# A fused adaptive-mixing and low-rank FFN kernel: W applied to unmixed x, the mixing matrix applied to the product

## What was changed

By associativity (A x) W = A (x W). The tile of x is transposed first, unmixed: a second load of x brings it as 32-partition blocks (`x_re`), and VectorE transposes those 32 x 32 blocks (`transpose_x`). High and low parts of xT are made by ScalarE and, from tile 4 on, by GpSimd. `product` now gives u = x W in PSUM; u is split into high (ScalarE) and low (VectorE), and `mix` multiplies the mixing matrix, itself now split into high and low, with u in three short-form products per half. GpSimd builds mixing matrices for two tiles per instruction, and the routing also works on two tiles at once. The order of features in W's transposes follows the new layout, and the first products are placed ahead of the conditioning network's end. The order of work on every engine is written anew. The diff's core:

```diff
-WARM = {"start": 9, "condT": 3, "h1": 2, "h2": 4, "att": 2, "ablk": 3, "y0": 4}
+WARM = {"start": 12, "condT": 2, "h1": 2}
...
+    x_q = x.rearrange("(t s) i (q e) -> t q i s e", s=SPT, q=DC)
...
+            def load_r(t):
+                wait_past(sp, xT_ok, t - RBUFS + 1)
+                for q in range(DC):
+                    sp.dma_start(x_re[q * CH:(q + 1) * CH, t % RBUFS], x_q[t, q]).then_inc(ld_r[t % RBUFS], 16)
...
         def _(pool):
+            def low_x(t):
+                pool.wait_ge(xT_h_ok, t + 1)
+                pool.tensor_tensor(xT_l[:, t % TBUFS], xT[:, t % 2], xT_h[:, t % TBUFS].bitcast(F32),
+                                   ALU.subtract).then_inc(xT_lp_ok, 1)
+
+            def low_matrices(p):
+
+                pool.wait_ge(ah_ok, p + 1)
+                pool.tensor_tensor(A_l[:, p % ABUFS].rearrange("p n t -> p (n t)"),
+                                   ablk[:].rearrange("p n s o -> p (n s o)"),
+                                   A_h[:, p % ABUFS].rearrange("p n t -> p (n t)").bitcast(F32),
+                                   ALU.subtract).then_inc(al_ok, 1)
...
+            for p in range(2, PAIRS):
+                pool.wait_ge(brow_ok, p - 1)
+                mixing_matrices(p)
+                if p < PAIRS - 1:
+                    pool.wait_ge(ablk_ok, p + 1)
+                    low_x(2 * p + 2)
+                    pool.wait_ge(xT_lp_ok, 2 * p)
+                    low_matrices(p)
+                    pool.wait_ge(al_ok, p + 1)
+                    low_x(2 * p + 3)
+                    pool.wait_ge(xT_lp_ok, 2 * p + 1)
...
         def _(pe):
-                for k in range(DC):
-                    last = pe.matmul(yT_bank(g, j)[:, k * P:(k + 1) * P], x_sb[:, j, k * P:(k + 1) * P], moving,
-                                     start=True, stop=True)
-                last.then_inc(yT_ps, 1)
...
+            def mix(t, h, bank):
+
+                pe.wait_ge(u_l_ok, 2 * t + h + 1)
+                pe.wait_ge(al_ok, t // 2 + 1)
+                a, n = t // 2 % ABUFS, t % 2
+                for m, (left, right) in enumerate(((A_h, u_h), (A_h, u_l), (A_l, u_h))):
+                    last = pe.matmul(banks[:, bank, 0:COLS[h]], left[:, a, n, :], right[:, t % UBUFS, h, 0:COLS[h]],
+                                     start=(m == 0), stop=(m == 2))
+                return last
...
+            product(0, 0)
...
+            product(0, 1)
+            product(1, 0)
...
+            product(1, 1)
...
+            product(2, 0)
...
+            for p in range(2, PAIRS - 1):
+                product(2 * p, 0)
+                core_pair(p - 2)
+                mix_first(2 * p - 2)
+                mix_first(2 * p - 1)
+                product(2 * p, 1)
+                mix_second(2 * p - 4)
+                tail(2 * p - 4)
+                product(2 * p + 1, 0)
+                mix_second(2 * p - 3)
+                tail(2 * p - 3)
+                product(2 * p + 1, 1)
+                z_transposes(p - 1)
...
         def _(act):
+            def high_u(t, h):
+                act.wait_ge(u_ps, 2 * t + h + 1)
+                wait_past(act, tail_ps, t - UBUFS + 1)
+                act.activation(u_h[:, t % UBUFS, h, 0:COLS[h]], u_ps_of(t, h), ACT.Copy).then_inc(u_h_ok, 1)
...
         def _(dve):
+            def transpose_x(t):
+
+                dve.wait_ge(ld_r[t % RBUFS], 16 * DC * (t // RBUFS + 1))
+                if t >= 2:
+                    dve.wait_ge(xT_h_ok, t - 1)
+                    wait_low_x(dve, t - 2)
+                dve.transpose(xT[:, t % 2].rearrange("p c (s i) -> p c s i", s=SPT),
+                              x_re[:, t % RBUFS].rearrange("p s (d c) -> p c s d", c=DC)).then_inc(xT_ok, 1)
...
+            def low_u(t, h):
+                dve.wait_ge(u_h_ok, 2 * t + h + 1)
+                low(u_l[:, t % UBUFS, h, 0:COLS[h]], u_ps_of(t, h), u_h[:, t % UBUFS, h, 0:COLS[h]]).then_inc(u_l_ok, 1)
```

More of the change, by code:

```diff
@@ L34, in adaln_ffn @@
     SK = SPT * KC
-    ABUFS = 4
[L36 to L44, removed]
+    assert E * R == P and O == DC * P and D % P == 0 and KO % P == 0 and TILES % 8 == 0 and BATCH == P
+    assert DC == SPT and CH == 32
+    HIGH, MIDDLE, LOW, BIAS = 0, 32, 64, 96
+    NBIAS = 5
+    XBUFS = 8
+    OBUFS = 8
+    RBUFS = 8
+    TBUFS = 4
+    UBUFS = 6
+    ABUFS = 4
+    x_t = x.rearrange("(t s) c d -> t (s c) d", s=SPT)
+    out_t = out.rearrange("(t s) c d -> t (s c) d", s=SPT)
+    x_q = x.rearrange("(t s) i (q e) -> t q i s e", s=SPT, q=DC)
     with ExitStack() as ctx:
@@ new lines, in adaln_ffn @@
+        x_sb = sb("x_sb", [P, XBUFS, D])
+        xT = sb("xT", [P, 2, DC, P])
+        xT_h = sb("xT_h", [P, TBUFS, DC, P], F32R)
+        xT_l = sb("xT_l", [P, TBUFS, DC, P], F32R)
+        u_h = sb("u_h", [P, UBUFS, 2, COLS[0]], F32R)
+        u_l = sb("u_l", [P, UBUFS, 2, COLS[0]], F32R)
+        small = sb("small", [P, 2, SM])
+        nmax = sb("nmax", [P, 2])
+        eprob = sb("eprob", [P, 2, E])
+        esum = sb("esum", [P, 2])
+        rinv = sb("rinv", [P, 2])
+        prob = sb("prob", [P, 2, E])
@@ L153, in acc @@
[L153 to L170, removed]
+        R1, U0 = 4, 5
@@ new lines, in adaln_ffn, with u_bank @@
+        w_banks = [banks[:, c] for c in range(OB)]
+        arT = banks[:, R1, 0:DC * SM]
+        kwrep_ps = banks[:, R1, 0:KO]
+        attcol_ps = banks[:, R1, 0:TILES * KC]
+        bwT = banks[0:2 * R, 3]
+        wsumT = banks[0:OB, 2, 0:P]
+        attm_ps = pz[0:SK, 0:TILES]
+        aggb_col_ps = pz[:, P:P + TILES]
+        aggb_row_ps = pz[0:TILES, 2 * P:3 * P]
+        wsum_bc = pz[:, 3 * P:3 * P + SM]
+        zT_ps_t = pz[:, 0:2 * P]
+        mT_ps_t = pz[0:BIAS, 2 * P:4 * P]
+        def u_bank(t, h):
+            return h if t == 1 else U0 + h
@@ L175, in adaln_ffn @@
         ld_ar, ld_bw, ld_bb = sem("ld_ar"), sem("ld_bw"), sem("ld_bb")
-        ld_wb = [sem(f"ld_wb{c}") for c in range(O // P)]
+        ld_wb = [sem(f"ld_wb{c}") for c in range(OB)]
         ld_cores = sem("ld_cores")
[L178 to L181, removed]
+        ld_x = [sem(f"ld_x{j}") for j in range(XBUFS)]
+        ld_r = [sem(f"ld_r{j}") for j in range(RBUFS)]
+        stored = [sem(f"stored{j}") for j in range(OBUFS)]
+        rows_back, tail_rows = sem("rows_back"), sem("tail_rows")
         one_set, zeros_set = sem("one_set"), sem("zeros_set")
@@ L205, in adaln_ffn, with wait_low_x @@
         core_h_ok, core_l_ok = sem("core_h_ok"), sem("core_l_ok")
[L207 to L211, removed]
+        xT_ok, xT_h_ok, xT_ld_ok, xT_lp_ok = sem("xT_ok"), sem("xT_h_ok"), sem("xT_ld_ok"), sem("xT_lp_ok")
+        u_ps, u_h_ok, u_l_ok, mix_ps = sem("u_ps"), sem("u_h_ok"), sem("u_l_ok"), sem("mix_ps")
+        small_ok, nmax_ok, eprob_ok, rinv_ok, prob_ok, z_ok = (
+            sem("small_ok"), sem("nmax_ok"), sem("eprob_ok"), sem("rinv_ok"), sem("prob_ok"), sem("z_ok"))
         zT_ps, zT_h_ok, zT_l_ok = sem("zT_ps"), sem("zT_h_ok"), sem("zT_l_ok")
-        mT_ps, mT_h_ok, mT_l_ok = sem("mT_ps"), sem("mT_h_ok"), sem("mT_l_ok")
-        brow_ok = sem("brow_ok")
+        mT_ps, mT_h_ok, mT_l_ok, brow_ok = sem("mT_ps"), sem("mT_h_ok"), sem("mT_l_ok"), sem("brow_ok")
         tail_ps, final_ok = sem("tail_ps"), sem("final_ok")
         block = ctx.enter_context(nc.Block())
-        def tile_of(g, j):
-            return g * GROUP + j
         def wait_past(eng, semaphore, n):
-            if not (isinstance(n, int) and n <= 0):
+            if n > 0:
                 eng.wait_ge(semaphore, n)
[L230 to L257, removed]
+        LOW_ON_DVE = (0, 2, 3)
+        def wait_low_x(eng, t):
+            if t in LOW_ON_DVE:
+                eng.wait_ge(xT_ld_ok, 2 * LOW_ON_DVE.index(t) + 2)
+            elif t == 1:
+                eng.wait_ge(xT_lp_ok, 1)
+            elif t >= 4:
+                eng.wait_ge(xT_lp_ok, t - 2)
         @block.sync
@@ L294, in _ @@
                              wsum_hl[:, part, :].bitcast(F32)).then_inc(tail_rows, 16)
[L295 to L300, removed]
+            for t in range(6, RBUFS):
+                load_r(t)
+            for t in range(2, XBUFS):
+                load_x(t)
+            for t in range(RBUFS, RBUFS + 3):
+                load_r(t)
+            for t in range(TILES):
+                if t == LAST:
@@ L316, in _ @@
-            run(sp, step)
-            for j in range(GROUP):
-                sp.wait_ge(stored[j], 16 * (GROUPS + (1 if j == GROUP - 1 else 0)))
+                        sp.wait_ge(final_ok, t + h + 1)
+                        sp.dma_start(out_t[t][:, cols], out_sb[:, t % OBUFS, cols]).then_inc(stored[t % OBUFS], 16)
+                else:
+                    sp.wait_ge(final_ok, t + 1)
+                    sp.dma_start(out_t[t], out_sb[:, t % OBUFS, :]).then_inc(stored[t % OBUFS], 16)
+                if t + XBUFS < TILES:
+                    load_x(t + XBUFS)
@@ L323, in _ @@
+                if t + RBUFS + 3 < TILES:
+                    load_r(t + RBUFS + 3)
```

(286 more changed lines are left out.)

564 lines of the change are left out of this document (201 added, 363 removed).

## What the kernel has to compute

```python
h = gelu(embedding @ W0 + b0); h = gelu(h @ W1 + b1)
att = softmax(h @ W2 + b2)                              # (128, 8)
agg_w = einsum('bk,koi->boi', att, weight[..., 0])      # a 32 x 32 mixing matrix per sample
agg_b = att @ bias_k
y = einsum('boi,bih->boh', agg_w, x) + agg_b[:, :, None]   # x: (128, 32, 512) f32
result = einsum('bsd,od->bso', y, W_base) + b_base         # 512 x 512
ax = einsum('bsd,rd->bsr', y, A_w)                         # R = 16
probs = softmax(einsum('bsd,ed->bse', y, router_w))        # E = 8
mixed = einsum('bseq,bse->bsq', einsum('bsr,erq->bseq', ax, cores), probs)
out = x + result + 2.0 * einsum('bsr,or->bso', mixed, B_w)
```

## Where the time went without the edit

| | before |
|---|---|
| time, median of 3 runs | 161.84 us (161.81 to 161.86) |
| the profiled execution's own time | 161.78 us |
| its span in the profile | 159.8 us |
| TensorE (PE) busy | 152.0 us, 95% of the span |
| VectorE (DVE) busy | 93.8 us, 59% |
| ScalarE (ACT) busy | 52.2 us, 33% |
| GpSimd (POOL) busy | 78.3 us, 49% |
| mean granted TensorE clock | 0.997 of full speed |
| moved by DMA | 18.48 MB, mean 116 GB/s |

### Its profile

The page is one execution under the profiler, slowest core; times in us unless marked ns, Lnnn a source line. Parts: engine busy times, 40 slices in busy tenths (PEclk is TensorE's granted clock), DMA queues, the critical chain, the costliest instruction groups (busy, mean ns, idle before and its releaser), DMA issues.

```text
span 159.8 us, 3579 instructions
## 1 busy us (share of the span) xinstructions
PE 152.0 (95%) x1227; PEld 148.6 (93%) x1227; DVE 93.8 (59%) x260; ACT 52.2 (33%) x155; POOL 78.3 (49%) x190
## 2 busy tenths in 40 slices
PE   6999999999999999999999999999999999999961
PEld 6778889999999999999999999999999999999950
DVE  2587375656574746555565748474655556474653
ACT  1657653141333333242314233332324131423210
POOL 7958888887556363636455654636363500010000
PEclk9999999999999999999999999999999999999998
DMA  3880332432416070705234251605261523030033
GB/s 58 270 289 0 80 100 104 140 128 91 174 66 201 4 259 4 236 27 185 82 93 173 88 178 47 217 4 198 67 211 56 189 74 135 2 120 11 1 135 131
DMA packets 11599, 18.48 MB, mean 116 GB/s; under 512 B 2179, under 2 KB 2947, under 8 KB 11582
## 3 DMA queue, kind: packets, MB, share of 16 engines
q1 hardware_dynamic: 10812, 18.12, 34.1%
q0 software_dynamic: 192, 0.13, 0.4%
q10 hardware_dynamic: 578, 0.01, 0.2%
HBM read 9.80 MB, written 8.39 MB: 114 GB/s over the span
## 4 chain that ended last, share of the span: by engine, by line
PE 87%; DVE 6%; ACT 2%; issue 2%; DVEq 0%; POOL 0%; POOLq 0%; ACTq 0%
PE pm L444 36%; PE pq L444 19%; PE px L424 17%; PE pm L472 3%; PE pz L454 2%; PE pq L480 2%; PE pq L472 1%; PE pz L459 1%; DVE WT_l L725 1%; PE pz L460 1%; PE px L444 1%; DVE yT_l L725 1%; ACT L658 1%; DVE out_sb L784 1%; PE pq L424 1%
## 5 line engine op out<-in xcount | busy, mean ns | idle before, releaser
L444 PE MATMUL pm<-WT_h,yT_h 128*128 128x256 f32 (+1 forms) x172 | 52.9, 307 | 0.3 <-DVE yT_l L725 0.3
L444 PE MATMUL pm<-WT_h,yT_l 128*128 128x256 f32 (+1 forms) x172 | 49.2, 286 | 0.0
L444 PE MATMUL pm<-WT_l,yT_h 128*128 128x256 f32 (+1 forms) x172 | 49.2, 286 | 0.0
L444 PEld LDWEIGHTS pm<-WT_h,yT_h 128*128 128x128 f32 x172 | 32.5, 189 | 0.5 <-issue 0.5
L424 PE MATMUL px<-ablk,x_sb 128*128 128x128 f32 x248 | 32.7, 275 | 0.1
L444 PEld LDWEIGHTS pm<-WT_l,yT_h 128*128 128x128 f32 x172 | 32.5, 189 | 0.0
L444 PEld LDWEIGHTS pm<-WT_h,yT_l 128*128 128x128 f32 x172 | 32.4, 188 | 0.0
L424 PEld LDWEIGHTS px<-ablk,x_sb 128*128 128x128 f32 x248 | 30.4, 191 | 0.3 <-DVE WT_l L725 0.3
L616 ACT ACTIVATE eprob<-small,nmax 128x8 f32<-128x8 f32 x32 | 9.6, 301 | 55.3 <-DVE nmax L740 55.3
L370 POOL TENSOR_TENSOR ablk<-term,bmask 128x128 f32<-128x128 f32 x31 | 12.4, 401 | 30.2 <-PE px L424 29.4
L444 PE MATMUL pq<-WT_h,yT_h 128*128 128x280 f32 (+1 forms) x80 | 24.6, 308 | 0.0
(11 more groups left out here) (146 smaller groups left out, 211.7 us busy)
## 6 DMA issues: line engine op xcount, KB each, us to landing
x_sb<-in_x_dram SPq DMA_DIRECT2D x32, 256.0 KB, 3.5
out_dram<-out_sb SPq DMA_DIRECT2D x31, 256.0 KB, 2.3
Wb_sb<-in_L_ffn_W_base_dram SPq DMA_DIRECT2D x4, 256.0 KB, 4.3
out_dram<-out_sb SPq DMA_DIRECT2D x2, 128.0 KB, 2.0
W_sb<-in_L_cond_W_dram SPq DMA_DIRECT2D x2, 64.0 KB, 2.9
cond_sb<-in_cond_dram SPq DMA_DIRECT2D x1, 64.0 KB, 2.4
Bw_sb<-in_L_ffn_B_w_dram POOLq DMA_DIRECT2D x2, 32.0 KB, 5.3
bias_rows<-aggb_hl SPq DMA_DIRECT2D x3, 16.0 KB, 2.2
```

The costliest lines, as they stand in the source:

```text
L444: last = pe.matmul(acc(t, half)[:, 0:COLS[half]], s[:, j % YBUFS, k, :], w[:, k, half, 0:COLS[half]], start=(k == 0 and n == 0), stop=(k = ...
```

## Timing with the edit

The kernel now needs 6.0% more time.

The changed kernel takes 171.52 us (171.29 to 172.08, 4 runs) against 161.84 us (161.81 to 161.86): 1.060 times as long, 95% interval 1.058 to 1.063. The forecast was 155.5 us.

What follows compares the result with a forecast made beforehand. TensorE was taken to bound the kernel from about 20 us on. From 161.8 us, less 3 for cheaper mixing and 3.7 in the head, plus 1 at the end, came about 156; predicted 155.5 us, range 151.5 to 161.

Steps and rivals of the forecast that it cites:

- TensorE bounds the steady stretch, and mixing on u in short form is a little cheaper: From about 20 us: 0.81 us of plain mixing becomes about 0.74 us; some 0.1 us a tile, about 3 us in all.
- VectorE and GpSimd stay under TensorE's pace: Per tile: VectorE from 2.9 to about 3.3 to 3.9 us, GpSimd from 2.4 to about 3.7, under TensorE's 4.2.
- the feared case of a slower engine: GpSimd's subtractions or transposes run half as long again; 4.6 us a tile, TensorE waits, kernel ends near 166 us.
- By 20.7 us I expect two more products done: Head: products run while attention and mixing matrices are made; two more products, 6 us, less three mixings owed, 2.3 us.
- the 3.7 us won in the head: Head, the larger part of the gain: about 3.7 us from products done earlier, less mixings still owed.
- waits in the new order may take or give a little: Whole kernel: caveat to the sum of about 156 us, with no size given for the waits.
- The longer way to the output, about 1 us: End of the kernel: the longer way from product to output costs perhaps 1 us.
- The strongest way to the slower side: GpSimd's subtractions or transposes half as long again: one engine takes 4.6 us a tile, TensorE waits, end near 166 us.

Runs made afterwards that it cites:

- the order mended on four engines: Changed kernel with x loads and W0 early, three instructions moved on ScalarE and VectorE, and GpSimd's second mixing matrices before tile 4's low x: 163.79 us.
- a reordering that gains nothing alone: Changed kernel with ScalarE's first matrix rounding, VectorE's sum of A and router rows, and tile 4's transpose moved earlier: 171.52 us.

## Review

### Why the prediction was wrong

The main cause of the slower time is the head: until tile 8's product TensorE idles 11.15 us where it idled 2.91, because SyncE, ScalarE, VectorE and GpSimd each work through a list in program order, and what TensorE needs next stands in those lists behind something that comes late. Putting the loads of x ahead of SyncE's wait for the bias rows, and nothing else, brought 171.52 us to 168.16; loading W0 earlier alone brought 170.04; these two together with three moved instructions on ScalarE and VectorE brought 164.14. So 7.4 us, three quarters of the 9.7 us lost, are a matter of order and not of the work that the change adds.

- **TensorE bounds the steady stretch, and mixing on u in short form is a little cheaper: right.** About 0.1 us a tile, 3 us in all, was expected; the figures it came from, 0.81 us for the old mixing and 0.74 for the new, give 0.07 us a tile, 2.2 us in all. A pair of tiles went from 8.66 to 8.37 us, 0.145 us a tile, and the 22 tiles between tile 8 and tile 30 gained 3.15 us. The mixing itself is near the 0.74 us that was priced, 0.39 us a tile for the wider half and 0.37 for the other. Part of the rest can be read from the traces: the first product slot behind a plain f32 matmul takes 0.20 to 0.21 us instead of 0.12 to 0.13, and a pair has four of these before and one after.
- **VectorE and GpSimd stay under TensorE's pace: right, narrowly for VectorE, whose size was added up wrongly.** 3.3 to 3.9 us a tile were expected of VectorE and 3.7 of GpSimd, under 4.2. The terms that were named for VectorE, 2.9 less 0.69 for a subtraction that goes, plus 0.87 for two that come and 0.7 to 1.4 for a transpose, give 3.8 to 4.5. In the steady stretch VectorE is busy 87.98 of 92.21 us, 4.0 us a tile, just above the range that was stated, and GpSimd 77.07 us, 3.5 us a tile. TensorE has no idle time there. The 512-column transpose took 1.106 us, inside the 0.7 to 1.4 expected. So the feared case of a slower engine that holds TensorE up all along did not come.
- **"By 20.7 us I expect two more products done": this step failed, and with it the 3.7 us won in the head.** At 20.7 us TensorE was halfway through the second half of tile 1's product; before, it had just finished tile 0's. That is less than one product more, and no mixing was done. Three products of 3.0 us by 20.7 us would have needed a start by 11.7 us and no break. The first product started at 13.17 us: TensorE waited 2.73 us for W0, which had been put behind half of W and the first x, and ran at half the full clock from 8 to 14.7 us. After that the four engines' lists made it wait: 1.79 us for a sum of router weights far down VectorE's list, 1.00 us for the first low part of a mixing matrix, 1.65 us for the low part of z, and more until 55 us. The step priced TensorE's slots alone, as if every input were there in time. What "waits in the new order may take or give a little" put at nothing is 8.24 us more of idle time in the head.
- **The longer way to the output, about 1 us: too small as a term.** From the start of tile 30's product to the end the kernel took 13.52 us and takes 20.10. Of these 6.58 us, 4.77 are busy time, in the main work put off (six tiles' second halves of the mixing and four tiles' first halves are still owed there), and 1.81 are idle. The work put off is no loss in itself, since it was not done in the head, but then the head ought to have been shorter by as much; it was 6.67 us longer.
- **The strongest way to the slower side was named wrongly.** A steady stretch at 4.6 us a tile was given as the danger; the loss came where the stretch is not steady.

Still open: with the order mended on four engines the kernel took 163.79 us, 2.0 us more than before. By its trace TensorE's idle time is 1.9 us more in the head and 1.8 us more in the end than before, and its busy time 1.4 us less. Shortening the end was not tried, so that its share of the rest is read from the trace and not shown by a run. The price of the half clock was not taken apart from the waits either. An estimate from the changed kernel's rows: three halves of products that ran wholly or in part at the lower clock took 2.36, 2.27 and 2.11 us where such halves took 1.62, 1.62 and 1.50 before, and three sets of transposes of W 2.59 us in all, start to next start, against 1.56, so some 3 us of TensorE's time in the head. How much of that reached the end is not shown. The kernel before ran 27 transposes of the identity to fill TensorE's waits and the changed one 16; putting them back was not tried.

### What to carry to other kernels

When a change replaces one tidy pipeline by a deeper one, price the head from every engine's program order, not from the busiest engine's slots: for each in-order list, the transfer queue too, ask what its first late entry is and what stands behind it. A load that waits for nothing belongs ahead of a transfer that waits for a result. And a reordering that gains nothing alone (here 171.52 us with and without it) is not refuted by that: with two others, which took away the waits in front of it, the three gained 7.4 us where their single gains add up to 4.9.

### What the runs showed of the hardware

**A VectorE instruction with two inputs from SBUF ended only when GpSimd's subtraction beside it had ended.** The product for z, 256 columns, took 0.42 us at its first run in the head, at 35.37 us, and 1.5 us in the steady stretch. Timeline of both engines after:

```profile
71.91 1.29 POOL L299 TENSOR_TENSOR xT_l<-xT,xT_h 128x512 fp32r<-128x512 f32 x1
71.97 1.51 DVE L770 TENSOR_TENSOR z<-small,prob 128x256 f32<-128x256 f32 x1
73.26 0.47 POOL L336 CAST tail_s<-bias_rows 3x256 fp32r<-3x256 f32 x1
```

It starts just behind GpSimd's subtraction and ends 0.28 us after it; with GpSimd idle, at 160.85 us, it took 0.43 us. The Trainium skill, "SBUF — State Buffer", section "SBUF: two separate sides", says that VectorE and GpSimd share a pair of ports as an exclusive lock for the whole instruction, for a VectorE instruction with two SBUF inputs too where GpSimd's reads SBUF; the trace agrees, 1.51 against 0.43 us. The subtractions of u, one of whose inputs lies in PSUM, stayed at 0.44 us. For two tiles' z at once this is (1.51 - 0.43) / 2 = 0.5 us of VectorE's 4.0 us a tile, and it was hidden behind TensorE.

**Issuing a transfer cost SyncE about 0.45 us at the start, of 64 KB and of 256 KB alike.** Twelve transfers of 64 KB for three tiles took 5.67 us to issue, two of 256 KB 0.91 us (timeline of SyncE after):

```profile
5.93 5.67 SPq L242 DMA_DIRECT2D x_re<-in_x_dram  x12
11.63 0.91 SPq L237 DMA_DIRECT2D x_sb<-in_x_dram  x2
```

Over the whole run the 128 issues of 64 KB took 0.33 to 1.48 us each, 0.43 us in the median; the first of the three small bias rows took 0.62 us.

The Trainium skill, "DMA: Bandwidth & Descriptors", section "Issuing engines are not separate DMA queues", calls the time to start a transfer usually small beside the transfer. Here four transfers a tile take 1.7 us of SyncE's time against a median of 2.7 us from issue to landing, which is not small beside it.

**The granted clock fell to its lower level (1.2 GHz of 2.4) twice in the head of the changed kernel,** at 8 us in the wait of 2.73 us for W0, and near 25 us, after a wait of 1.79 us that ended at 23.27 us. A slot of the first product then took 0.23 us instead of 0.13. With W0 loaded early, and so without the first of these waits, it fell all the same: it stood at 0.64 from 10 to 12 us and 0.51 from 12 to 14 us, behind waits of 0.38 and 0.87 us. In the kernel before, whose longest wait between 8 and 32 us was 0.43 us and which ran more transposes of the identity there, it stayed at the higher level in that stretch. Whether the shorter waits or the transposes kept it up was not tried.

**The recorded clock can miss a stretch.** Busy times and granted clock from 8 to 10 us (the clock is the third number from the end) and the transposes of a quarter of W there, first of the changed kernel, then with the loads of x early:

```profile
8.00:10.00 2.00, 1.90 (x9) 1.57 (x9) 0.95 (x1) 0.58 (x2) 0.85 (x2) 0.50 1.02 272
8.69 1.06 PE L492 MATMUL banks<-ident,Wb_sb 128*128 128x128 f32 x4
```

```profile
8.00:10.00 2.00, 1.72 (x7) 1.39 (x8) 1.02 (x1) 0.40 (x2) 0.83 (x2) 1.00 1.10 275
8.87 1.06 PE L490 MATMUL banks<-ident,Wb_sb 128*128 128x128 f32 x4
```

The second profile gives a clock of 1.00, but the transposes took the same 1.06 us as at 0.50 in the first (0.60 to 0.66 us in the kernel before), and the second slot of its first product took 0.23 us. So the clock of a head is better read from slots too.
